# Two layers of graph mixing with layer norms: the last four graphs take the loop's forms of their steps, the last two with their sums in the bank

## The diff under test

The tail's steps take the loop's forms: add of x and of bias with their sums, the negated mean on POOL, squares on ACT, centred halves, the scaled weight, and the reciprocal on DVE. This holds for all graphs but the last two (END + 2 and END + 3). For those x and bias are put into the bank ahead, by one float32 product with the identity each, the mixing and the aggregation accumulate onto them, and bn_stats, the centring and the output read the bank. The values of graph END move from the loop's last turn to behind it, banks are shared out anew, some tiles get a second place, and the order of each engine's list after the loop is another (TensorE's is shown; those of ACT, DVE and POOL are rewritten likewise, with waits added where tiles are used again).

```diff
         END = B - GROUP
-        LN1, LN2 = range(END - 2), range(END - 3)
+        LN1, LN2 = range(END + 2), range(END + 2)
         spare_f32 = xt[:, :].rearrange("p c n -> p (c n)")
         end_p = [spare_f32[:, k * 2 * P:(k + 1) * 2 * P] for k in range(2)]
         end_down = spare_f32[:, 4 * P:5 * P]
+        end_res1 = spare_f32[:, 5 * P:9 * P]
+        end_trash = spare_f32[:, 9 * P:13 * P]
...
         def v_bank(g):
-            return setup_ps if g > END and g % 2 else v_ps
+            return s_ps[1] if g > END and g % 2 else v_ps
+
+        def kv_bank(g):
+            return setup_ps if g == END + 3 else kv_ps
+
+        def l1_bank(g):
+            return hu_ps[0] if g == END + 3 else l1_ps
+
+        def res1_tile(g):
+            return end_res1 if g >= END - 1 and g % 2 else res1
+
+        def w1s_tile(part, g):
+            if g >= END - 1 and g % 2:
+                return hu[:, 0, 0, 3].rearrange("p b l n -> p (b l n)")[:, part * P:(part + 1) * P]
+            return w1s[:, part, :]
...
             def mix_values(g):
                 pe.wait_ge(v_lo, g + 1)
                 pe.wait_ge(kt_lo, g + 1)
-                if g >= 1:
+                if 1 <= g and g in LN1:
                     pe.wait_ge(res1_set, g)
                 for a, b in PASSES:
-                    mm = pe.matmul(kv_ps[:, :], kt[:, a, g % 2, :], v_tile(b, g),
-                                   start=(a, b) == PASSES[0], stop=(a, b) == PASSES[-1])
+                    mm = pe.matmul(kv_bank(g)[:, :], kt[:, a, g % 2, :], v_tile(b, g),
+                                   start=(a, b) == PASSES[0] and g in LN1, stop=(a, b) == PASSES[-1])
                 mm.then_inc(kv_mm, 1)
...
             def aggregate(g):
-                weight = w1
                 pe.wait_ge(x1_lo, g + 1)
-                if g < END - 2:
-                    weight = w1s
-                    pe.wait_ge(w1s_lo, g + 1)
-                if g >= 1:
+                pe.wait_ge(w1s_lo, g + 1)
+                if 1 <= g and g in LN2:
                     pe.wait_ge(res2_set, g)
                 for a, b in PASSES:
-                    mm = pe.matmul(l1_ps[:, :], weight[:, a, :], x1[:, b, g % 2, :],
-                                   start=(a, b) == PASSES[0], stop=(a, b) == PASSES[-1])
+                    mm = pe.matmul(l1_bank(g)[:, :], w1s_tile(a, g), x1[:, b, g % 2, :],
+                                   start=(a, b) == PASSES[0] and g in LN2, stop=(a, b) == PASSES[-1])
                 mm.then_inc(l1_mm, 1)
...
                     turn_k(m - 1)
-                pe.wait_ge(v_lo, m + 1)
-                values(m + 1).then_inc(v_mm, 1)
+                if m + 1 < END:
+                    pe.wait_ge(v_lo, m + 1)
+                    values(m + 1).then_inc(v_mm, 1)
...
+            def put_x(g):
+                if g == END + 2:
+                    pe.wait_ge(res1_set, g)
+                else:
+                    pe.wait_ge(kt_lo, END + 1)
+                pe.wait_ge(xn_in[g % GROUP], 16 * (g // GROUP + 1))
+                pe.matmul(kv_bank(g)[:, :], ident[:, :], xn[:, g % GROUP, :], start=True, stop=False)
+
+            def put_bias(g):
+                if g == END + 2:
+                    pe.wait_ge(res2_set, g)
+                else:
+                    pe.wait_ge(kt_lo, END + 2)
+                pe.matmul(l1_bank(g)[:, :], ident[:, :], bias[:, :], start=True, stop=False)
+
...
+            values_at_end(END)
+            score_at_end(END)
             mix_values(END - 2)
-            score_at_end(END)
+            aggregate(END - 3)
             score_at_end(END + 1)
-            aggregate(END - 3)
-            turn_k(END - 1)
             turn_scores(END)
             score_at_end(END + 2)
+            turn_k(END - 1)
+            score_at_end(END + 3)
+            mix_values(END - 1)
             turn_scores(END + 1)
-            mix_values(END - 1)
-            score_at_end(END + 3)
+            aggregate(END - 2)
             values_at_end(END + 1)
+            turn_scores(END + 2)
             turn_k(END)
-            aggregate(END - 2)
+            values_at_end(END + 2)
+            turn_scores(END + 3)
+            turn_k(END + 1)
             mix_values(END)
-            turn_k(END + 1)
-            turn_scores(END + 2)
-            turn_scores(END + 3)
-            values_at_end(END + 2)
-            mix_values(END + 1)
             aggregate(END - 1)
             values_at_end(END + 3)
+            mix_values(END + 1)
             turn_k(END + 2)
+            put_x(END + 2)
+            put_x(END + 3)
+            turn_k(END + 3)
             aggregate(END)
             mix_values(END + 2)
-            turn_k(END + 3)
             mix_values(END + 3)
             aggregate(END + 1)
+            put_bias(END + 2)
+            put_bias(END + 3)
             aggregate(END + 2)
             aggregate(END + 3)
...
-                act.activation(y[:, g % 2, :], res2[:, g % 2, :], ACT.Identity,
+                act.activation(y[:, g % 2, :], res2[:, g % 2, :] if g in LN2 else l1_bank(g)[:, :], ACT.Identity,
                                scale=rstd[:, (g + 1) % 2, 1:2],
                                bias=shift[:, (g + 1) % 2:(g + 1) % 2 + 1]).then_inc(y_set, 1)
 
...
-            def x1_high(g):
-                act.wait_ge(x1_set, g - END + 3)
-                act.activation(x1[:, 0, g % 2, :], x1f[:, :], ACT.Copy).then_inc(x1_hi, 1)
-
             def centred_high(g):
                 act.wait_ge(mean1_set, g + 1)
-                act.activation(x1[:, 0, g % 2, :], res1[:, :], ACT.Identity,
+                if g >= END - 2:
+                    act.wait_ge(l1_mm, g - 1)
+                act.activation(x1[:, 0, g % 2, :], res1_tile(g) if g in LN1 else kv_bank(g)[:, :], ACT.Identity,
                                bias=neg_mean[:, g % 2, 0:1]).then_inc(x1_hi, 1)
 
             def square_1(g):
+                if g >= END - 2:
+                    act.wait_ge(mean1_set, g + 1)
+                    act.wait_ge(square1_set, g)
                 if g >= 2:
-                    act.wait_ge(square2_set, g - 1)
-                act.activation(x1f[:, :], res1[:, :], ACT.Square, bias=neg_mean[:, g % 2, 0:1],
+                    act.wait_ge(square2_set, min(g - 1, END - 3))
+                act.activation(x1f[:, :], res1_tile(g), ACT.Square, bias=neg_mean[:, g % 2, 0:1],
                                accum_out=squares[:, g % 2, 0:1]).then_inc(square1_set, 1)
 
...
             def w1s_high(g):
                 act.wait_ge(rstd_set, g + 1)
-                act.activation(w1s[:, 0, :], w1f[:, 1, :], ACT.Copy, scale=rstd[:, g % 2, 0:1]).then_inc(w1s_hi, 1)
+                if g >= END - 2:
+                    act.wait_ge(l1_mm, g if g == END - 2 else g - 1)
+                act.activation(w1s_tile(0, g), w1f[:, 1, :], ACT.Copy, scale=rstd[:, g % 2, 0:1]).then_inc(w1s_hi, 1)
...
             def add_bias(g):
                 dve.wait_ge(l1_mm, g + 1)
-                if g in LN2:
-                    dve.scalar_tensor_tensor(res2[:, g % 2, :], l1_ps[:, :], 1.0, bias[:, :], ALU.mult, ALU.add,
-                                             accum_out=sums[:, (g + 1) % 2, 1:2]).then_inc(res2_set, 1)
-                    return
-                if g + 3 >= B:
+                if g >= END - 3:
                     dve.wait_ge(y_set, g - 1)
-                dve.tensor_tensor(res2[:, g % 2, :], l1_ps[:, :], bias[:, :], ALU.add).then_inc(res2_set, 1)
-
-            def mean_1(g):
-                dve.wait_ge(ident_set, 1)
-                dve.wait_ge(stats1, g - END + 3)
-                dve.bn_aggr(moments[:, g % 2, 0, :], stats[:, 0, :]).then_inc(moments1, 1)
+                    dve.wait_ge(mean2_set, g - 1)
+                    dve.wait_ge(square2_set, g - 1)
+                dve.scalar_tensor_tensor(res2[:, g % 2, :], l1_ps[:, :], 1.0, bias[:, :], ALU.mult, ALU.add,
+                                         accum_out=sums[:, (g + 1) % 2, 1:2]).then_inc(res2_set, 1)
 
             def hu_low(m, k):
                 dve.wait_ge(hu_hi[k], m + 5)
                 rest(hu_out(1, m + C, k), by_graph(hu_ps[k][:, :]), hu_out(0, m + C, k)).then_inc(hu_lo[k], 1)
 
-            def mean_2(g):
-                dve.wait_ge(res2_set, g + 1)
-                dve.bn_stats(stats[:, 1, :], res2[:, g % 2, :]).then_inc(stats2, 1)
-                dve.wait_ge(ident_set, 1)
-                dve.wait_ge(stats2, g - END + 4)
-                dve.bn_aggr(moments[:, (g + 1) % 2, 1, :], stats[:, 1, :]).then_inc(moments2, 1)
-
             def norm_row(g):
...
-            def normal_1(g):
-                dve.wait_ge(end_rstd1, g - END + 3)
-                dve.wait_ge(x1_lo, g)
-                if g == END - 2:
-                    dve.wait_ge(square2_set, END - 3)
-                dve.tensor_scalar(x1f[:, :], res1[:, :], moments[:, g % 2, 0, 0:1], rstd[:, g % 2, 0:1],
-                                  ALU.subtract, ALU.mult).then_inc(x1_set, 1)
-
...
             def add_x(g):
```

(216 more changed lines are left out.)

133 lines of the change are left out of this document (66 added, 67 removed).

## The program it belongs to

```python
def L0(h, adj, W_lang, W_grav, W_V, W_O, gate_logit, log_sigma):
    z_l, z_g, v = h @ W_lang.T, h @ W_grav.T, h @ W_V.T
    not_eye = 1.0 - eye(N)
    zn = z_l / max(norm(z_l), EPS)
    A_l = max(zn @ zn.T, 0) * not_eye
    sq = sum(z_g * z_g, -1)
    d2 = max(sq + sq.T - 2 * z_g @ z_g.T, 0)
    A_g = exp(-d2 / (2 * exp(log_sigma) ** 2)) * not_eye
    K_l, K_g = (A * adj / max(rowsum(A * adj), EPS) for A in (A_l, A_g))
    K = sigmoid(gate_logit) * K_l + (1 - sigmoid(gate_logit)) * K_g
    return (K @ v) @ W_O.T

def L1(x, adj, bias):
    return einsum('bnf,nm->bmf', x, adj * adj) + bias

x = layernorm(x + L0(x, adj, ...))
x = layernorm(x + L1(x, adj, bias))
```

## Where the time went without the edit

| what | value |
|---|---|
| time, median of 3 runs (lowest to highest) | 1189.95 us (1188.82 to 1189.97) |
| profiled execution: its own time, its span | 1189.95 us, 1188.2 us |
| granted TensorE clock, mean of the span | 0.992 |
| busy share of the span: PE, DVE, ACT, POOL | 99%, 76%, 71%, 43% |
| chain that ended last, by engine | PE 96%, POOL 2%, issue 1% |
| add of x in the stretch after the loop (L879), x6 | 685 ns each |
| add of bias there (L805), x7 | 681 ns each |
| power of one column there (L1088), x6 | 565 ns each |
| scaling of the weight, ACT (L642), x122 | 402 ns each |
| centred low half, DVE (L883), x122 | 745 ns each |

### One profiled run, no edit

One profiled execution on the slowest core, in us unless ns is written; L12 is line 12 of the kernel. 1 busy time (PEld: TensorE's weight loads), 2 busy tenths in 40 slices (PEclk: granted clock), 3 DMA queues, 4 the chain that ended last, 5 costly groups with the idle time before them and its releaser, 6 DMA issues.

```text
span 1188.2 us, 21623 instructions
## 1 busy us (share of the span) xinstructions
PE 1170.8 (99%) x6054; PEld 995.4 (84%) x6054; DVE 906.7 (76%) x3114; ACT 842.2 (71%) x1930; POOL 511.5 (43%) x1559
## 2 busy tenths in 40 slices
PE   9999999999999999999999999999999999999985
PEld 8888888888888888888888888888888888888873
DVE  6477777877777778777777777777777777787786
ACT  5467777767767777677777677777777777776753
POOL 0334444444444444444443444444444444434456
PEclk9999999999999999999999999999999999999996
DMA  5222223232332232332322322323323323223212
GB/s 195 76 68 100 92 99 99 88 116 87 101 102 88 96 106 87 104 99 88 110 93 88 115 88 89 115 87 97 107 87 103 100 87 111 92 96 107 70 59 71
DMA packets 76999, 114.78 MB, mean 97 GB/s; under 512 B 9552, under 2 KB 25552, under 8 KB 76880
## 3 DMA queue, kind: packets, MB, share of 16 engines
q1 hardware_dynamic: 76880, 113.41, 28.9%
HBM read 79.76 MB, written 33.62 MB: 95 GB/s over the span
## 4 chain that ended last, share of the span: by engine, by line
PE 96%; POOL 2%; issue 1%; DVE 0%; ACT 0%; POOLq 0%; DVEq 0%
PE v_ps L386 29%; PE hu_ps L372 20%; PE s_ps L426 15%; PE hu_ps L376 12%; PE kv_ps L415 7%; PE l_ps L445 7%; PE s_ps L406 2%; PE s_ps L464 1%; PE s_ps L360 1%; PE kv_ps L360 0%; PE l_ps L360 0%; POOL rstd L1096 0%; POOL x L1103 0%; PE hu_ps L360 0%; PE setup_ps L334 0%
## 5 line engine op out<-in xcount | busy, mean ns | idle before, releaser
L386 PE MATMUL v_ps<-vo_w,ht 128*128 128x512 f32 x1512 | 378.0, 399 | 0.0
L386 PEld LDWEIGHTS v_ps<-vo_w,ht 128*128 128x128 f32 x1512 | 275.7, 189 | 52.4
L372 PE MATMUL hu_ps<-ht,u_hi 128*128 128x512 f32 x1016 | 274.5, 392 | 0.0
L372 PEld LDWEIGHTS hu_ps<-ht,u_hi 128*128 128x128 f32 x1016 | 182.9, 189 | 31.3
L426 PEld LDWEIGHTS s_ps<-hu,ht 128*128 128x128 f32 x1512 | 198.0, 191 | 9.8
L426 PE MATMUL s_ps<-hu,ht 128*128 128x256 f32 x1512 | 201.0, 283 | 0.0
L376 PE MATMUL hu_ps<-ht,u_lo 128*128 128x512 f32 x635 | 186.4, 391 | 0.0
L876 DVE SCALAR_TENSOR_TENSOR work<-kv_ps,xn 128x512 f32<-128x512 f32 x122 | 84.4, 692 | 129.0 <-PE kv_ps L415 129.0
L717 DVE TENSOR_TENSOR hu<-hu_ps,hu 128x512 fp32r<-128x512 f32 x254 | 173.1, 682 | 3.1 <-ACT hu L567 3.1
L591 ACT ACTIVATE hu<-hu_ps 128x512 fp32r<-128x512 f32 x248 | 147.9, 596 | 3.3 <-PE hu_ps L376 3.1
L1038 POOL TENSOR_SCALAR neg_mean<-sums 128x1 f32<-128x1 f32 x121 | 25.1, 208 | 274.2 <-DVE rows L800 274.2
(11 more groups left out here) (188 smaller groups left out, 1993.2 us busy)
## 6 DMA issues: line engine op xcount, KB each, us to landing
xt<-xt_dram SPq DMA_DIRECT2D x128, 256.0 KB, 3.7
xn<-x_dram SPq DMA_DIRECT2D x128, 256.0 KB, 3.9
out_dram<-rows SPq DMA_DIRECT2D x128, 256.0 KB, 3.2
norm_cols<-norm_scratch SPq DMA_DIRECT2D x124, 64.0 KB, 2.9
norm_scratch<-norm_turned SPq DMA_DIRECT2D x124, 0.5 KB
xt<-w_lang_dram SPq DMA_DIRECT2D x4, 256.0 KB, 3.8
work<-w_grav_dram SPq DMA_DIRECT2D x1, 1024.0 KB, 7.0
xn<-w_v_dram SPq DMA_DIRECT2D x1, 1024.0 KB, 9.3
```

Of the source, the lines that this page charges most:

```text
L372: pe.matmul(ps[:, :], u_hi[:, kind, d, c, :], ht[:, 0, (m // C) % 2, d, :, :], start=(d == 0), stop=False)
L386: mm = pe.matmul(v_bank(m)[:, :], ht[:, a, (m // GROUP) % 2, c, m % GROUP, :], vo_w[:, b, c, :], start=(c == 0 and (a, b) == VALUE_PASSES[0]),
```

## Expected

GpSimd, with VectorE behind it, was taken to pace the 47.2 us after the loop; 5 to 6 us upstream plus about 2.5 at the end made about 8 us less: 1182.0 us, 8 in 10 between 1177.5 and 1187.5.

## Timing with the edit

The edit saved 0.79% of the run time.

The kernel went from 1189.80 us to 1180.16 us (medians of 6 runs each; 1179.82 to 1180.87 after), a ratio of 0.9921 with a 95% interval of 0.9909 to 0.9934: 9.6 us faster. The profiled execution took 1180.60 us, its span is 1178.7 us.

The account below looks back on a forecast made before the run.

Parts of the forecast that it names:

- The balance of work: Stretch after the loop: net about 7.5 us less on GpSimd, 6 less on VectorE, about 9 more on ScalarE.
- VectorE's sum: Stretch after the loop: VectorE loses about 14 us of steps and gains about 8, net 6 us less.
- The float32 products: Last two graphs: four added TensorE products, each bounded by 1.4 us, 5.7 us in all, mostly in idle time.
- The closing chain: Very end, last graph: adds and normalisation leave the chain, the power runs beside the centring, about 2.5 us shorter.
- 5 to 6 us from POOL: Stretch after the loop, upstream of the very end: gain from GpSimd's lighter work, out of its net 7.5 us.
- The way to the other side: After the loop: ScalarE's squares ahead of copies starve TensorE, its clock falls, 3 us longer, to 1193; slower given 0.08.

## Looking back

### Why the prediction was right, and where it was off

The main cause of the 9.6 us: in the stretch after the loop, small steps of GpSimd, with VectorE's behind them, decided when TensorE could go on, and the change takes 7.7 us of work from GpSimd and 7.4 us from VectorE. The stretch fell from 47.2 to 37.3 us. On the chain of work that ended last GpSimd had 25.6 us before and has 4.8 after, and TensorE 3.7 and then 26.3. With 9.1 us of idle work put back on GpSimd alone, the changed kernel took 1186.2 us instead of 1180.2, so 6 of the 9.6 us go when that engine is loaded again. About 1.2 us of these 6 may be contention, as two VectorE steps ran longer beside the idle work.

Point by point:

- That the change acts only behind the loop, and that GpSimd sets the pace there with VectorE behind it: right. With only its low halves and reciprocals moved from GpSimd to VectorE, the kernel before gained 2.1 us; VectorE was then busy 35.2 of 44.2 us and had 17.5 us of the chain, where it had 4.8.
- The balance of work: forecast 7.5 us less on GpSimd, measured 7.7; about 6 less on VectorE, measured 7.4; about 9 more on ScalarE, measured 7.2, which brought it to 27 us, below the stretch. Two things were missing from VectorE's sum: the last graph's plain low half (0.7 us) leaves it too, and two of its steps had been lengthened by GpSimd's low halves, by 1.1 and 0.55 us.
- The float32 products: bounded by 1.4 us each, and taken to run mostly in idle time. Each took 0.9 us. The two that put x into the banks ran from 1162.64 to 1164.46 us and lie on the chain. TensorE would have waited for a part of that time only: the last graph's K was ready at 1163.7 us, and its turn began behind the products, at about 1164.5. So they held it back by some 0.7 us. The two that put the bias held back the aggregation behind them by about 0.5 us (its operands were ready at 1170.07 us, it began at 1170.56).
- The closing chain, forecast at 2.5 us. From the last mixing to the end it was 15.2 us before and is 12.7 after, 2.5 us. That the figures agree is in part luck. The last graph's mixing and aggregation each ran 0.8 us shorter, as TensorE's clock was then 1.00 and not 0.50, and the forecast did not count that; so no run shows that the steps which left the chain are worth 2.5 us by themselves. The run with the last two graphs in the loop's forms, 1183.4 us, does not show it either: its 3.3 us, within about 2.5 by the two intervals (0.9932 to 0.9965 against 0.9909 to 0.9934), compare the bank form with another one than that of the kernel before.
- The term that was mis-sized is the upstream one, "5 to 6 us from POOL". Up to the last mixing 7.4 us were gained. It was counted as GpSimd's alone, and the 6 us that VectorE was forecast to lose were given no price. What ends the gain there is TensorE's own work, 26.3 of the 27.6 us up to the last mixing.
- The way to the other side, ScalarE's queue starving TensorE and its clock falling, did not come. TensorE was busy all of 1150 to 1160 us, and its clock stayed at 1.00 up to 1175 us. What the clock is worth stays open within about 1 us: with the last two graphs in the loop's forms, four unused float32 products held it at 1.00 instead of 0.72 in one of the last windows, and the median moved by 0.3 us.

What the new order of the lists and the added banks give beside the new steps stays open. With the new order and banks but the old steps the kernel took 1202.5 us, 12.7 more than before, so they are no gain by themselves; but in that run the old steps stood in lists not laid out for them, and GpSimd sat idle for 9.8 us ahead of its low halves. The new steps in the old lists were not tried. The parts don't add up either: loading GpSimd again costs 6 us and the loop's forms for the last two graphs 3.3, while the kernel before gains only 2.1 from moving GpSimd's work to VectorE.

The share of contention between VectorE and GpSimd was not isolated, but its size can be read. In the kernel before, while a low half ran on GpSimd, one small VectorE step took 1.38 us instead of 0.28 and another 0.90 instead of 0.35, 1.65 us together. First VectorE's, then GpSimd's rows of that timeline:

```profile
1151.40 1.38 DVE L779 CUSTOM_DVE_ANT_0 scores<-xt,ident 128x128 f32<-128x128 f32 x1
...
1154.38 0.55 DVE L859 TENSOR_SCALAR work<-work,moments,rstd 128x512 f32<-128x512 f32 x1
1154.84 0.28 DVE L779 CUSTOM_DVE_ANT_0 scores<-xt,ident 128x128 f32<-128x128 f32 x1
...
1170.82 0.90 DVE L794 SCALAR_TENSOR_TENSOR kmat<-work,coef,kmix 128x128 f32<-128x128 f32 x1
```

```profile
1151.35 1.29 POOL L1103 TENSOR_TENSOR x<-work,x 128x512 fp32r<-128x512 f32 x1
...
1154.51 0.69 POOL L1058 TENSOR_SCALAR share<-inv_norm,gates 128x1 f32<-128x1 f32 x1
...
1170.31 1.26 POOL L1103 TENSOR_TENSOR x<-work,x 128x512 fp32r<-128x512 f32 x1
```

VectorE's step at 1151.40 began just behind GpSimd's and ended just behind it. The other way round, GpSimd's one-column step at 1154.51 took 0.69 us under VectorE's normalisation (L859), where the shortest of its kind took 0.29. The Trainium skill says in "SBUF — State Buffer", section "Who interferes with whom", that a VectorE instruction with two SBUF inputs, or in a 2-port mode, and a GpSimd instruction that reads SBUF exclude each other for a whole instruction; these rows agree. The change removes both long partners, GpSimd's low half and VectorE's normalisation. VectorE's centred low half comes in, and beside one of these a one-column mean on GpSimd took 0.54 us (at 1160.51 us) instead of 0.22.

### What to carry to other kernels

Read a pipeline's drain by itself: a page in which TensorE is 99% busy says nothing on a tail in which four engines share the pace. When two engines gate such a stretch together, price the relief of both: moving 9 us of work from one to the other gave 2.1 us here. Then ask which engine paces the stretch next; here it was TensorE, with 26.3 of the 27.6 us up to the last mixing. Before a form is judged by undoing it, lay the lists of in-order engines out for the undone form and look for a step that waits behind another graph's: one and the same exchange of forms cost 6.6, 5.8 and 3.3 us under three lists.

### What the runs showed of the hardware

- Needless steps on GpSimd cost their own length only in part: 9.1 us of work in the tail cost 6.1 us, and that includes 1.2 us by which two VectorE steps beside them grew.
- A 128x512 float32 product with the identity takes 0.9 us at a clock of 1.00 and shows as two instructions; a product in three float32r passes starts the next one 0.70 us later (1165.26 to 1165.96 us in the changed kernel).
- With four unused float32 products TensorE's clock was 1.00 and 0.96 in two windows in which it otherwise showed 0.72 and 0.63. A three-pass product is 0.7 us longer at half clock (1.62 against 0.94 us), yet the kernel's median moved by only 0.3 us, with about 1 us of noise.
- A two-column power on GpSimd takes 0.73 us, one of one column 0.57 us, and VectorE's reciprocal of the same two columns 0.16 us.
